# Cross-attention and eight experts on one core: a token table in place of whole rows in slots, and a first batch whose weights arrive in ten pieces

**Profile.** One profiled execution on the slowest core, in us unless ns is written; L12 is line 12 of the kernel. 1 busy time (PEld: TensorE's weight loads), 2 busy tenths in 40 slices (PEclk: granted clock), 3 DMA queues, 4 the chain that ended last, 5 costly groups with the idle time before them and its releaser, 6 DMA issues. The chain is left out here.

```text
span 1793.5 us, 32842 instructions
## 1 busy us (share of the span) xinstructions
PE 1680.7 (94%) x11760; PEld 1416.0 (79%) x11761; DVE 763.8 (43%) x1588; ACT 756.7 (42%) x1096; POOL 240.2 (13%) x251
## 2 busy tenths in 40 slices
PE   6799999999999999999999999938899999999986
PEld 5588888888888888888888888727788888888875
DVE  4124243342432442433424324137535465545587
ACT  3336345354363453453543634515323234333453
POOL 1010110110110101101101101011202020201122
PEclk9899999999999999999999999967899999999998
DMA  7884554544635544545446355317524354334462
GB/s 258 238 235 121 143 141 124 143 122 119 167 97 139 153 105 129 139 117 154 112 113 167 93 136 130 89 48 261 191 95 139 116 161 162 126 124 153 128 226 72
DMA packets 104206, 254.85 MB, mean 142 GB/s; under 512 B 25009, under 2 KB 25265, under 8 KB 103648
## 3 DMA queue, kind: packets, MB, share of 16 engines
q1 hardware_dynamic: 91232, 223.29, 44.1%
q0 software_dynamic: 12928, 30.90, 5.5%
HBM read 127.47 MB, written 44.15 MB: 96 GB/s over the span
## 5 line engine op out<-in xcount | busy, mean ns | idle before, releaser
L434 ACT ACTIVATE probs<-ps_scores 125x896 f32<-125x896 f32 x384 | 346.8, 918 | 163.3 <-PE ps_scores L818 162.2
L1248 PE MATMUL ps_h<-xs_hl,w_hl 128*128 128x448 f32 (+2 forms) x1536 | 283.4, 344 | 23.8 <-DVE w_hl L1164 13.2
L1248 PEld LDWEIGHTS ps_h<-xs_hl,w_hl 128*128 128x128 f32 x1536 | 262.0, 201 | 48.5 <-issue 21.7
L1263 PE MATMUL ps_y<-w_hl,hid_hl 128*112 128x512 f32 x1056 | 264.7, 403 | 4.7 <-DVE hid_hl L1164 4.7
L818 PE MATMUL ps_scores<-q_st,k_st 96*125 96x224 f32 x1536 | 238.6, 284 | 26.3 <-DMA k_st<-kq_hl 13.6
L818 PEld LDWEIGHTS ps_scores<-q_st,k_st 96*125 96x125 f32 x1536 | 205.5, 190 | 72.7 <-issue 38.2
L1263 PEld LDWEIGHTS ps_y<-w_hl,hid_hl 128*112 128x112 f32 x1056 | 185.8, 179 | 60.9 <-DVE hid_hl L1164 5.8
L1164 DVE TENSOR_TENSOR w_hl<-w_raw,w_hl 128x1024 fp32r<-128x1024 f32 x128 | 161.8, 1305 | 148.8 <-ACT w_hl L1125 142.2
L1125 ACT CAST w_hl<-w_raw 128x1024 fp32r<-128x1024 f32 x64 | 67.1, 1049 | 190.6 <-PE ps_y L1263 190.6
L1136 ACT ACTIVATE hid<-ps_h,b1s 128x448 f32<-128x448 f32 x128 | 80.9, 634 | 141.1 <-PE ps_h L1248 130.1
L774 PE MATMUL ps_a<-ctx_hl,wk_hl 128*128 128x376 f32 x576 | 121.3, 342 | 12.6 <-DVE ctx_hl L499 12.5
(11 more groups left out here) (170 smaller groups left out, 2019.1 us busy)
## 6 DMA issues: line engine op xcount, KB each, us to landing
k_st<-kq_hl SPq DMA_DIRECT2D x768, 93.8 KB, 2.2
w_raw<-w SPq DMA_DIRECT2D x128, 512.0 KB, 4.4
q_st<-kq_hl SPq DMA_DIRECT2D x192, 112.0 KB
slots<-rows POOLq DMA_DIRECT2D x8, 1799.0 KB
ctx_raw<-ctx_t SPq DMA_DIRECT2D x32, 375.0 KB, 4.4
res<-slots SPq DMA_DIRECT2D x8, 903.0 KB, 8.5
x_in<-x SPq DMA_DIRECT2D x16, 448.0 KB, 3.8
x_res<-x SPq DMA_DIRECT2D x16, 448.0 KB, 3.6
```

The source lines that it names most:

```text
L434: nc.scalar.activation(probs[0:SP, i % PB].rearrange("p (a h) l -> p a (h l)", a=2), ps_s[0:SP, i % 2, :, 0:2 * L], ACT.Sigmoid).then_inc( ...
L1248: last = mm(ps_h[:, f % 4, 0:n_slots], w1_hl[:, c % 2, a, k, m * P:(m + 1) * P], xs_hl[:, d, k, 0:n_slots], start=(k == 0 and n == 0), sto ...
L1263: last = mm(ps_y[0:TP, i, :], hid_hl[:, f % 4, a, i * TP:(i + 1) * TP], w2_hl[:, c % 2, d, m, :], start=(f == 0 and n == 0), stop=(f == FT ...
```

**Old kernel.**

| | value |
|---|---|
| median of 3 runs | 1798.5 us |
| profiled execution, its time | 1795.38 us |
| profiled execution, its span | 1793.5 us |
| busy share of the span | PE 94%, PEld 79%, DVE 43%, ACT 42%, POOL 13% |
| the eight clears, `slots<-rows` | 1799.0 KB each |
| an indirect DMA of GpSimd (L1086, x32) | 1510 ns, mean on the engine |
| HBM | read 127.47 MB, written 44.15 MB |

**Reference program.**

```python
def _L0_xattn_ref(query, key, value, Wq, Wk, Wv, Wo):
    q = (query @ Wq.T).reshape(B, L, H, D) * scale          # B 16, L 224, H 16, D 32
    k = (key @ Wk.T).reshape(B, -1, H, D)                   # 750 rows
    v = (value @ Wv.T).reshape(B, -1, H, D)
    scores = jax.nn.sigmoid(jnp.einsum('blhd,bshd->bhls', q, k))
    o = jnp.einsum('bhls,bshd->blhd', scores, v).reshape(B, L, E)
    return o @ Wo.T

def _L0_ffn_ref(x, W_sw, b_sw, W1, b1, W2, b2):
    routes = jnp.argmax(softmax(xf @ W_sw + b_sw), axis=-1) # 3584 tokens, 8 experts
    ...
    pos_tok = ...                                           # rank of the token in its expert
    keep = pos_tok < capacity                               # capacity 448
    buf = buf.at[routes, pos_safe].set(xs)
    h = _gelu(jnp.einsum('ecd,edf->ecf', buf, W1) + b1[:, None, :])
    expert_out = jnp.einsum('ecf,efd->ecd', h, W2) + b2[:, None, :]
    final = jnp.where(keep[:, None], expert_out[routes, pos], xs)

x = x + _L0_xattn_ref(_layernorm(x), ctx_1024, ctx_1024, ...)
x = x + _L0_ffn_ref(_layernorm(x), ...)
```

**Patch.**

`slots` goes. GpSimd stores each batch's normed rows in order into `xrows`, stores residual (or final row) in order into `out`, and scatters only the token number into `table`, which is blanked by one small DMA. The expert phase loads an expert's token numbers from `table`, then gathers its rows from `xrows` and its residuals from `out` with four indirect DMAs each on GpSimd. In the first batch the weights arrive in ten pieces: half the columns of `wk` chunk by chunk between the context's chunks, two halves of `wq`, two of `wv`, the other half of `wk`, then `wo`. TensorE projects the keys of groups 0 and 1 chunk by chunk, then turns x and projects queries, then values. The input rows are loaded early; two context chunks lie aside in `probs`.

```diff
+        W_STEPS = tuple(("k", slice(k, k + 1), HALVES[0], v_sb[:, k:k + 1, HALVES[0]]) for k in range(KC))
+        W_STEPS += tuple(("q", ALL, cols, as_weights(rows_all[:], "a b")[:, :, cols]) for cols in HALVES)
+        W_STEPS += tuple(("v", slice(k, k + 2), slice(0, D), as_weights(probs[:], "a b c")[:, k:k + 2, :]) for k in (0, 2))
+        W_STEPS += (("k", ALL, HALVES[1], as_halves),)
+        W_STEPS += (("o", ALL, slice(0, D), as_weights(rows_all[:], "a b")),)
+        W_K, W_Q, W_V, W_K2, W_O = 0, 4, 6, 8, 9
...
         @block.sync
         def _(sp):
-            sp.dma_start(w_tmp[0], wk_t).then_inc(w_in[0], 16)
             for k in range(KC):
-                sp.dma_start(ctx_raw(k), ctx_t[0, k]).then_inc(raw_in[k], 16)
-            sp.dma_start(w_tmp[1], wv_t).then_inc(w_in[1], 16)
+                load_weights(W_K + k)
+                sp.dma_start(ctx_raw(k, True), ctx_t[0, k]).then_inc(raw_in[k], 16)
+                if k == 2:
+                    sp.dma_start(x_in, x_rows(0)).then_inc(x_in_s, 16)
+            load_weights(W_Q)
             sp.dma_start(cst[:], consts).then_inc(cst_in, 16)
-            sp.dma_start(w_tmp[2], wq_t).then_inc(w_in[2], 16)
-            hold(sp, ctx_lo, 3)
-            sp.dma_start(x_in, x_rows(0)).then_inc(x_in_s, 16)
-            hold(sp, w_lo, 2)
-            sp.dma_start(w_tmp[3], wo_t).then_inc(w_in[3], 16)
...
+            load_weights(W_Q + 1)
+            load_weights(W_V)
+            load_weights(W_V + 1)
+            hold(sp, ctx_lo, 2)
+            load_weights(W_K2)
...
             def scatter(r):
 
                 hold(pool, rows_ready, r + 1)
-                hold(pool, sent, 64 * r + 16 * CLEARS)
+                hold(pool, sent, 64 * r + 16)
+                pool.dma_start(xrows[token_rows(r), :].rearrange("(i p) d -> p i d", p=TP), rows[:, :, 0:D]).then_inc(sent, 16)
                 for i in range(NT):
                     nc.gpsimd.indirect_dma_start(
-                        out=slots, out_offset=bass.IndirectOffsetOnAxis(ap=slot_i[:, i:i + 1].bitcast(U32), axis=0),
-                        in_=rows[:, i, :], in_offset=None, bounds_check=T - 1, oob_is_err=False).then_inc(sent, 16)
-                for i in range(NT):
-                    nc.gpsimd.indirect_dma_start(
-                        out=out, out_offset=bass.IndirectOffsetOnAxis(ap=drop_i[:, i:i + 1].bitcast(U32), axis=0),
-                        in_=xn2[:, i, :], in_offset=None, bounds_check=T - 1, oob_is_err=False).then_inc(sent, 16)
-
-            def clear(parts):
-
-                hold(pool, cleared, 2)
-                n = T // TP // CLEARS
-                for q in parts:
-                    dst = slots[q * n * TP:(q + 1) * n * TP, :].rearrange("(i p) c -> p i c", p=TP)
-                    pool.dma_start(dst, rows[:, 0:1, :].broadcast_to([TP, n, ROW])).then_inc(sent, 16)
+                        out=table, out_offset=bass.IndirectOffsetOnAxis(ap=slot_i[:, i:i + 1].bitcast(U32), axis=0),
+                        in_=tok_i[:, i:i + 1], in_offset=None, bounds_check=T - 1, oob_is_err=False).then_inc(sent, 16)
+                pool.dma_start(out[token_rows(r), :].rearrange("(i p) d -> p i d", p=TP), xn2[:]).then_inc(sent, 16)
...
+            def first_keys():
+
+                for k in range(KC):
+                    pe.wait_ge(w_lo, W_K + k + 1)
+                    pe.wait_ge(ctx_lo, k + 1)
+                    for g in (0, 1):
+                        for h in (0, 1):
+                            for n, (a, c) in enumerate(three):
+                                last = mm(k_bank(0, g, h)[:, 0:HALF + 1], w_hl["k"][:, a, k, g * P:(g + 1) * P],
+                                          ctx_hl[:, c, k, h * (HALF - 1):h * (HALF - 1) + HALF + 1],
+                                          start=(k == 0 and n == 0), stop=(k == KC - 1 and n == 2))
+                            if k == KC - 1:
+                                last.then_inc(k_proj, 1)
...
                 if first:
-                    pe.wait_ge(w_lo, 1)
-                    project_k(b, 0, 0)
+                    first_keys()
+                    pe.wait_ge(cst_in, 16)
+                    for i in range(NT):
+                        pe.wait_ge(xn_ready, i + 1)
+                        turn(x_in, i, first_turn[i], xn_turned)
+                    pe.wait_ge(xnt_lo, 2)
+                    pe.wait_ge(k_lo, 2)
+                    for i in range(2):
+                        pe.wait_ge(w_lo, W_Q + i + 1)
+                        project_q(0, i)
+                    pe.wait_ge(q_lo, 1)
+                    project_v(b, 0)
...
+            def load_tokens(e):
+                after(sp, tok_kept, e)
+                sp.dma_start(tok_next[:], slot_tokens(e), allow_slow_non_contiguous=True).then_inc(tok_in, 16)
...
+            def gather(e, dst, src, index, done):
+
+                for i in range(NST):
+                    pool.indirect_dma_start(
+                        out=dst[:, i, :], out_offset=None, in_=src,
+                        in_offset=bass.IndirectOffsetOnAxis(ap=index[:, i:i + 1].bitcast(U32), axis=0),
+                        bounds_check=T - 1, oob_is_err=False).then_inc(done, 16)
+
+            def gather_slots(e):
+                hold(pool, tok_in, 16 * (e + 1))
+                after(pool, xs_turned, KC * e)
+                gather(e, xs_in, xrows, tok_next, xs_in_s)
...
+            def body(e, first=False, last=False):
                 if not first:
                     store(e - 1)
+                    hold(pool, stored, 16 * NST * e)
+                hold(pool, xs_in_s, 16 * NST * (e + 1))
+                nc.gpsimd.tensor_copy(tok[:], tok_next[:]).then_inc(tok_kept, 1)
+                hold(pool, tok_kept, e + 1)
+                gather(e, res, out, tok, res_in)
+                if not last:
+                    gather_slots(e + 1)
```

More of the change, by code:

```diff
@@ L140, in attention_phase @@
         x_res = x_res_all[0:TP]
-        rows_all = sb("rows", [P, NT, ROW])
+        rows_all = sb("rows", [P, NT, 2 * D])
         rows = rows_all[0:TP]
@@ L166, in attention_phase @@
         slot_i = sb("slot_i", [TP, NT], I32)
-        drop_i = sb("drop_i", [TP, NT], I32)
+        tok_i = sb("tok_i", [TP, NT], I32)
+        blank = sb("blank", [P, T // P], I32)
         cst_in, router_in = sem("cst_in"), sem("router_in")
-        w_in = [sem(f"w_in{i}") for i in range(4)]
+        w_in = [sem(f"w_in{i}") for i in range(10)]
         raw_in = [sem(f"raw_in{k}") for k in range(4)]
@@ L224, in o_out, with v_bank @@
             return ps_o if g < G - 1 else ps_c
-        def v_bank(t):
+        def v_bank(b, t):
+            if isinstance(b, int) and b == 0:
+                return (ps_a, ps_b, ps_c)[t % 3]
             return (ps_b, ps_c, ps_a, ps_a, ps_b, ps_c)[t]
         turn_bank, q_bank = (ps_b, ps_c), (ps_a, ps_b)
+        first_turn = (ps_s[:, 0, 0, :], ps_s[:, 1, 0, :])
         x2_bank = (ps_a, ps_c)
@@ L327, in split_hi @@
                         after(pool, k_proj, 8 * b)
-                    nc.gpsimd.tensor_copy(ctx_hl[:, 0, k, :], ctx_raw(k)).then_inc(ctx_hi, 2 if first else 1)
+                    nc.gpsimd.tensor_copy(ctx_hl[:, 0, k, :], ctx_raw(k, first)).then_inc(ctx_hi, 2 if first else 1)
             def inverse_std(ready, done, mv, var, rstd, n):
@@ L392, in weights @@
             def weights(n):
+                name, chunks, cols, place = W_STEPS[n]
                 act.wait_ge(w_in[n], 16)
-                nc.scalar.copy(w_hl[w_order[n][0]][:, 0], w_tmp[n]).then_inc(w_hi, 1)
-            for n in range(3):
+                nc.scalar.copy(w_hl[name][:, 0, chunks, cols], place).then_inc(w_hi, 1)
+            act.wait_ge(mhalf_set, 1)
+            nc.scalar.activation(sgp[:, :, 0], mhalf[:], ACT.Sigmoid)
+            for n in range(W_K, W_K + KC):
                 weights(n)
@@ L448, in body @@
                     k_split(b, 0, 0)
[L449 to L452, removed]
+                    k_split(b, 0, 1)
+                    weights(W_Q)
                     for i in range(NT):
[L454 to L463, removed]
+                        turned(0, i, first_turn[i], xnt_hi, xn_turned)
+                    weights(W_Q + 1)
+                    weights(W_V)
+                    queries(0, 0)
+                    weights(W_V + 1)
+                    queries(0, 1)
+                    k_split(b, 1, 0)
+                    k_split(b, 1, 1)
+                    weights(W_K2)
+                    values(b, 0)
+                    values(b, 1)
+                    weights(W_O)
+                    for t in (2, 3, 4, 5):
+                        values(b, t)
+                else:
+                    k_split(b, 0, 1)
+                    for t in (0, 1, 2):
+                        values(b, t)
+                    k_split(b, 1, 0)
+                    k_split(b, 1, 1)
+                    for t in (3, 4, 5):
+                        values(b, t)
                 for i in range(NI):
@@ L574, in wide @@
```

(61 more changed lines are left out.)

169 lines of the change are left out of this document (82 added, 87 removed).

**Predicted.** TensorE sets the end, 94% busy in steady batches and experts; the change acts on first-batch holes and the seam. 1798.5 - 12.5 (earlier start) - 11.5 (clears) + 5 (seam) = 1779.5, taken as 1778 us, range 1767 to 1790.

**After the run.** Change in run time: -0.4%.

The changed kernel takes 1791.28 us (median of 7 runs, 1785.39 to 1793.27) against 1797.07 us before (7 runs); the ratio is 0.996, 95% interval 0.9944 to 0.9976. It is faster, by about 6 us where some 20 were forecast. The profiled execution has a span of 1790.5 us, 3.0 less than the one of before.

What follows compares the result with a forecast made beforehand.

Steps and rivals of the forecast that it cites:

- the steady batches: Batches after the first: TensorE is 94% busy there, and the change was expected to leave that alone.
- the seam between the phases: Before the experts: token numbers, four indirect DMAs of about 1.5 us each, then landing beside first weight chunks; charged 5 us.
- the earlier start: First batch: TensorE starts near 7 instead of 12.54 us, scores at about 45 instead of 57.48; gain 12.5 us.
- the removed clears: First batch: without eight stores sharing DMA engines with stacking, 8 of 9.39 us wait and about 3.5 of slow matmuls go: 11.5.
- the end of the wait for the queries: First batch, before the scores: the 3.11 us wait for stacked queries should go through reordering, within the 12.5 us gain.
- slow matmuls behind the wait of 9.39 us: First batch, after the wait at 89.39: eight score matmuls took 2.02 instead of 1.03; about 3.5 us gained without clears.
- The way to a slower kernel that was named: Late gathers: TensorE waits some 5 us at seven expert changes, 10 at the seam; first batch gains 20; about 1824; slower 0.05.
- Gathers of later experts: Expert phase: these have most of an expert's time as slack and cost nothing; in the slower case they come late.

**Why the gain was less than a third of the forecast.**

The forecast said 1778 us from 1798.5, and the kernel took 1791.28. Two of its steps failed: the steady batches were taken as untouched and cost 9.2 us, and the seam between the phases was charged 5 us and cost 12.6. Behind the first of these costs and 5.25 us of the second stands one cause.

**The main cause.** The token numbers were scattered as 4-byte writes into neighbouring places of a dense table, many of them into the same 64 bytes, and this held up the completion of the store queued behind them. The proof is one edit: with the same 4-byte writes spaced 64 bytes apart the kernel took 1776.83 us (ratio to the kernel before 0.9877, 0.9849 to 0.9905), where the dense table took 1791.28, and 1793.59 on the chip of that run. That is 14 to 17 us, about what the forecast missed (13). The store of 448 KB into `out`, which stands behind those scatters, landed in 5.4 us instead of 9.4. Rows of 64 bytes did the same (1778.31 us). The Trainium skill, DMA: Bandwidth & Descriptors, Specifications, says that a DMA below 512 bytes is done by read-modify-write. Here 4 and 64 bytes, both below, landed alike (3.9 and 3.8 us) when no two writes shared 64 bytes, so size alone was not the price; no run tried 512 bytes. Why near writes are slow, and how far apart is enough between 4 and 64 bytes, stays open.

**The first batch: right as a sum, wrong in its parts.** The forecast gave 12.5 us to the earlier start and 11.5 to the removed clears (eight large stores that blanked the old tensor), 24 together; the first batch's output projection came 25.3 us sooner (89.23 against 114.50 us). But the clears were most of it: with the table alone and the old first batch it came at 96.23, 18.3 us sooner. The forecast had credited the end of the wait for the queries, which small DMAs copy beside the clears, to the new order; it went with the clears alone, and the scores began at 51.77 instead of 57.48. It had also counted 3.5 us for slow matmuls behind the wait of 9.39 us and put them down to the clears. They were slow by TensorE's granted clock, 0.54 after that wait, and cost 2.1 us more than the same matmuls at 1.00; another 2.8 us, behind the queries' wait of 3.11 at 0.53, it had not counted. The new order was worth 7 to 8 us with the clears gone. With the new order alone, and the clears put back to begin 12 us later than before, the projection came at 120.45, 6 us later than before the change, and the kernel took 1796.42 us: the scores began 9.5 us sooner, but the keys' stacking then waited 15.03 and 9.87 us. So the split failed and the sum held; that the two errors cancelled was luck.

**The middle batches: wrong.** The forecast said that the change leaves the steady batches alone. They cost 9.2 us, 15 times 0.6. The step passed over a wait that was already there: VectorE may write a batch's residual only when the batch before has been stored. Before, those stores landed in time for TensorE; now VectorE waited 85.6 us for them in the middle batches instead of 38.0, and TensorE waited for the PSUM bank that the residual reads, 6.5 us in all. With that wait moved to the next instruction that needs it TensorE's wait was gone, the time per batch fell from 71.15 to 70.71 us (70.54 before) and the kernel took 1785.85 us. In other runs with the dense table the wait was 6.1, 12.2 and, with the old first batch, 16.7 us; why it varies was not settled.

**The seam: mis-sized, and part of it not counted.** The forecast charged 5 us for the gather of the first expert's rows; from the last output projection to the first hidden matmul the seam lost 12.6 (58.22 against 45.58 us). Of this 5.25 us came before the expert phase began, from the slow completion of the last batch's stores, which the forecast took as equal; spaced writes brought that stretch, first store to first load of the expert phase, back to 9.16 us from 14.65 (9.40 before). The rest is the gather: 15.88 us from the phase's first load to the turning of the rows on TensorE instead of 6.64, a term of 9.2 where 5 was charged. Two parts of it were measured: the gather waited for the clearing of a tile it does not touch (2.1 us, seen with that wait removed), and it shared the DMA engines with the first 4 MB of weights (3.8 us, with three of their four chunks held back until the rows had landed; on one chip, in the kernel with the other changes below, the time fell by 4.1 us, from 1776.21 to 1772.15). With both of these removed, and table rows of 64 bytes, the stretch took 9.32 us, so the gather itself cost some 2.7 us more than the plain load before it. The Trainium skill, DMA: Bandwidth & Descriptors, Issuing engines are not separate DMA queues, states that DMAs of all issuing engines run on the same 16 engines; the gather issued by GpSimd beside loads issued by SyncE agrees: turned 2.2 us after its last issue with the weights held back, 6.6 us with them in flight.

**The way to a slower kernel that was named did not happen.** Gathers of later experts were to keep TensorE waiting at each change of expert; the experts took 575.73 us against 575.34. (In the profiles of the other runs with the same expert code they took 570.0 to 577.0, so differences of a few us there mean nothing.) A slower kernel did come of the table with the old first batch, 1812.15 us, but through the stores.

**Where the forecast's number lay.** With the writes spaced the kernel took 1776.83 us against 1778 forecast, but not by the forecast's terms alone. In that profile the first batch gave 26.3 us (24 forecast), the middle batches cost 4.1 (none), the seam 8.3 (5), and the experts, which the spacing does not touch, were 5.4 us shorter (none): the near hit is in part luck. All four changes together, table rows of 64 bytes, the moved wait, the gather's own gate and the weights behind the gather, took 1772.15 us (ratio 0.9841, 0.9815 to 0.9866).

**What to carry to other kernels.**

When an index table is built by scattered DMA writes, try giving each entry 64 bytes of its own, and look at the landing times of the stores queued around the scatter, not at its bytes: the scatter wrote less than 1 KB per batch and cost 14 to 17 us. A wait that costs nothing today is a term of the sum as soon as the change touches what it waits for; list the waits on every semaphore whose producers change. Two gains on one resource are priced only when each has been measured with and without the other: here the new order gave nothing beside clears, which then also began later, and 7 to 8 us without them.

**What the runs showed of the hardware that was not expected.**

- A store's landing can lie 5.6 us behind its last bytes. With the dense table the store into `out` moved its last bytes by 1186.4 and landed at 1192.0 us; with spaced entries the two were within one slice of 0.45 us. The Trainium skill, DMA: Bandwidth & Descriptors, Queues, rings and completion order, says, of DMAs issued by SyncE and ScalarE, that a semaphore increment lands only after every earlier write of its DMA engine, across that engine's queues; the store here was GpSimd's. A late landing behind slow small writes agrees with it, and the traces do not show the writes themselves.
- More bytes can be faster: rows of 64 bytes in place of 4 took the scatter's landing from 5.9 to 3.8 us.
- Removing eight stores of 1799 KB that no one waited for directly brought the first batch forward by 18.3 us, through the small copies that ran beside them and through TensorE's clock, which was 0.53 and 0.54 behind the waits for those copies and 1.00 without them.
